# A decoder layer on one core: an order of their own for the steps that only make keys

## The diff under test

The 18 steps without values get a function `keys_step` of their own on three engines. On TensorE both projections come first, then one decay product, the query sums, the other decay product and the grams. On ScalarE both taps follow the SiLUs directly, then the copy of the query sums, then all exponents. On VectorE the convolution of block 3 moves from the start of the next step into the step itself, behind that of block 2, and the decayed grams go between the two preparations of decay rows for the next step. SyncE and GpSimd keep their order. One line more goes into step 0 of the other kind: its convolution of block 3 is already done.

```diff
 ScalarE
+            def keys_step(k):
+                kp = back(k)
+                if exists(kp):
+                    silu_kq(kp, 2)
+                    squares(kp)
+                    silu_kq(kp, 3)
+                tap(k, 2)
+                tap(k, 3)
+                if exists(kp):
+                    query_sums(kp)
+                for n in units_of(None, k):
+                    exponents(n)
...
 VectorE
+            def keys_step(k):
+                for b in (2, 3):
+                    for m in (1, 2, 3):
+                        conv(k, b, m)
+                ahead = units_of(None, (k[0], k[1] + 1)) if k[1] + 1 < len(AT_STEP) else range(0)
+                for n in ahead[:1]:
+                    decay_rows(n)
+                if exists(back(k)):
+                    decayed_grams(back(k))
+                for n in ahead[1:]:
+                    decay_rows(n)
+                if k[1] == 14:
+                    lane_scales((0, 0))
+                if k[1] == 2:
+                    ternary_scales()
+                if k[1] in (3, 5):
+                    ternary(0, k[1] // 4)
+                if k[1] in (15, 17):
+                    ternary(1, k[1] // 16)
...
-                if exists(back(k)):
+                if exists(back(k)) and not begins(v):
                     for m in (1, 2, 3):
                         conv(back(k), 3, m)
...
 TensorE
+            def keys_step(k):
+                units = units_of(None, k)
+                project(k, 2, XK, "ld_xk")
+                project(k, 3, XK, "ld_xk")
+                for n in units[:1]:
+                    decays(n)
+                chain_free(None, k)
+                if exists(back(k)):
+                    query_sums(back(k))
+                for n in units[1:]:
+                    decays(n)
+                if exists(back(k)):
+                    grams(None, k)
```

More of the change, by code:

```diff
@@ L809, in query_sums @@
                 A_.activation(QS[s], psQ, ACT.Copy).then_inc(S["qs_ev"], 1)
+            def keys_step(k):
[10 more added lines that the diff above has]
+                    exponents(n)
             def step(v, k):
-                w, kp = (None if v is None else back(v)), back(k)
+                if v is None:
+                    keys_step(k)
+                    return
+                w, kp = back(v), back(k)
                 if begins(v):
@@ L838, in step @@
                     silu_v(v, 1)
-                units = units_of(v, k)
-                for n in units[:1]:
-                    exponents(n)
                 if exists(k):
                     tap(k, 3)
-                for n in units[1:]:
-                    exponents(n)
             schedule(act, step)
@@ L1095, in step @@
                     lane_scales(back(k, 14))
[L1097 to L1106, removed]
             schedule(dve, step)
@@ L1397, in step @@
                     off_diagonal(v)
-                if exists(back(k)) and v is not None:
+                if exists(back(k)):
                     query_sums(back(k))
@@ L1408, in step @@
                     project(k, 2, XK, "ld_xk")
[L1409 to L1412, removed]
                 if exists(w):
@@ L1418, in step @@
                     project(k, 3, XK, "ld_xk")
-                for n in units[1:]:
-                    decays(n)
             schedule(pe, step)
```

## The computation

```python
q = _l2norm(_causal_conv_silu(x @ Wq, qcw, qcb))   # 16 heads of 128
k = _l2norm(_causal_conv_silu(x @ Wk, kcw, kcb))
v = _causal_conv_silu(x @ Wv, vcw, vcb)            # 16 heads of 256
alpha, beta = sigmoid(x @ Wa), sigmoid(x @ Wb)
def step(state, inp):                              # over 64 tokens
    state = state * at
    err = vt - einsum('bhkv,bhk->bhv', state, kt)
    state = state + bt * einsum('bhk,bhv->bhkv', kt, err)
    ot = einsum('bhkv,bhk->bhv', state, qt)
```

## The kernel as it stood

| | |
|---|---|
| time, median of 3 (lowest, highest) | 2353.35 us (2348.67, 2357.3) |
| the profiled execution: its own time, its span | 2356.54 us, 2354.8 us |
| busy: TensorE matmul, VectorE, ScalarE, GpSimd | 90%, 79%, 65%, 41% of the span |
| chain that ended last, by engine | PE 73%, ACT 12%, issue 6%, DVE 5% |

### Its profile

How to read it: one execution, slowest core, us unless ns; L and a number is a source line. 1 busy time by engine, 2 the same in 40 slices (tenths; PEclk the granted TensorE clock), 3 DMA queues, 4 the chain that set the end, 5 groups by cost and what they waited for, 6 DMA issues and landing times.

```text
span 2354.8 us, 61496 instructions
## 1 busy us (share of the span) xinstructions
PE 2118.6 (90%) x23576; PEld 1360.6 (58%) x23576; DVE 1858.8 (79%) x2942; ACT 1537.9 (65%) x2881; POOL 960.7 (41%) x1312
## 2 busy tenths in 40 slices
PE   2478679999999999999999999999888889999998
PEld 2233246655665665565666556556555567777776
DVE  6876578989889888888988989988765476666665
ACT  3476657777777777777777777777656355555554
POOL 1004553825528255382653826538370112222222
PEclk9989899999999999999999999999999999999999
DMA  8646543242333324324333332433321110111100
GB/s 292 184 93 145 123 112 89 69 112 82 96 94 99 88 71 119 90 74 114 89 87 93 101 96 71 113 88 80 99 75 48 51 33 24 34 34 32 35 18 19
DMA packets 374258, 204.17 MB, mean 87 GB/s; under 512 B 304464, under 2 KB 329808, under 8 KB 372048
## 3 DMA queue, kind: packets, MB, share of 16 engines
q1 hardware_dynamic: 373968, 200.23, 30.9%
HBM read 128.06 MB, written 72.09 MB: 85 GB/s over the span
## 4 chain that ended last, share of the span: by engine, by line
PE 73%; ACT 12%; issue 6%; DVE 5%; DMA 2%; SPq 1%; POOL 0%; ACTq 0%; DVEq 0%; POOLq 0%
PE PS L1290 22%; PE PS L1304 14%; PE PS L1368 6%; PE PS L1383 5%; ACT XN L795 4%; PE PS L1529 4%; PE PS L1341 3%; ACT Y L772 3%; PE PS L1272 3%; PE PS L1458 3%; PE PS L1491 3%; PE PS L1519 2%; PE PS L1325 2%; PE PS L1332 2%; PE PS L1477 2%
## 5 line engine op out<-in xcount | busy, mean ns | idle before, releaser
L1030 DVE SCALAR_TENSOR_TENSOR Y<-PS,CW,Y 128x504 f32<-128x504 f32 (+2 forms) x1536 | 1115.4, 732 | 254.2 <-ACT Y L765 220.8
L765 ACT ACTIVATE Y<-PS,CW 128x512 f32<-128x512 f32 x512 | 396.0, 773 | 347.5 <-PE PS L1290 343.2
L1304 PE MATMUL PS<-WOS,XN 128*128 128x256 f16 x3072 | 379.1, 273 | 4.1 <-DVE XN L1045 3.1
L1304 PEld LDWEIGHTS PS<-WOS,XN 128*128 128x128 f16 x3072 | 301.1, 98 | 97.4 <-DVE XN L1045 6.5
L1290 PE MATMUL PS<-XK,WH 128*128 128x512 f16 x1024 | 308.6, 383 | 10.6 <-issue 8.5
L1290 PE MATMUL PS<-XV,WH 128*128 128x512 f16 x1024 | 310.3, 385 | 1.9 <-DMA XV<-XHD 1.9
L595 POOL TENSOR_SCALAR KD<-SCR 128x32 f32<-128x32 f32 x16 | 8.1, 507 | 723.0 <-DMA SCR<-PGD 723.0
L620 POOL TENSOR_TENSOR SCR<-SCR 128x31 f32<-128x31 f32 (+15 forms) x496 | 286.3, 577 | 38.8
L617 POOL TENSOR_TENSOR SCR<-SCR 128x31 f32<-128x31 f32 (+15 forms) x496 | 264.8, 534 | 38.9
L795 ACT ACTIVATE XN<-PS,KN 128x256 f32<-128x256 f32 x512 | 212.2, 465 | 16.3 <-PE PS L1304 16.3
L1045 DVE TENSOR_TENSOR XN<-Y,XN 128x512 f16<-128x512 f32 x256 | 202.7, 792 | 10.9 <-ACT Y L772 10.9
(11 more groups left out here) (143 smaller groups left out, 3205.4 us busy)
## 6 DMA issues: line engine op xcount, KB each, us to landing
PGD<-SCR SPq DMA_DIRECT2D x128, 256.0 KB, 2.1
SCR<-PGD SPq DMA_DIRECT2D x128, 256.0 KB, 3.2
EQD<-XN SPq DMA_DIRECT2D x32, 512.0 KB, 4.1
SCR<-EQD SPq DMA_DIRECT2D x128, 128.0 KB, 2.6
SCR<-QND SPq DMA_DIRECT2D x128, 128.0 KB, 3.1
SCR<-in_wall SPq DMA_DIRECT2D x8, 1024.0 KB, 6.6
SCR<-PGD SPq DMA_DIRECT2D x64, 128.0 KB, 2.8
ED<-SCR SPq DMA_DIRECT2D x16, 512.0 KB, 2.8
```

The costliest lines, as they stand in the source:

```text
L765: A_.activation(Y[:, b, :], PJ[b][:, :], ACT.Identity, scale=CW[:, h[1] % NH, cw0 + 3:cw0 + 4], bias=CW[:, h[1] % NH, cw0 + 4:cw0 + 5]).th ...
L1030: V_.scalar_tensor_tensor(yv[:, :, m:T], pv[:, :, 0:T - m], CW[:, h[1] % NH, cw0 + 3 - m:cw0 + 4 - m], yv[:, :, m:T], ALU.mult, ALU.add).t ...
L1304: ins = mm(VWB[:, E * i:E * i + E], VHL[:, vk, n, P * a:P * a + P], WOS[:, wk, 2 * (w[1] % NH) + n, :], start=(t == 0), stop=(t == 5))
```

## On the chip

Faster: a run takes 1.5% less time than it did.

| | before | after |
|---|---|---|
| time, median of 4 | 2351.07 us | 2316.16 us |
| lowest, highest | 2348.67, 2357.3 | 2313.97, 2320.41 |
| ratio (95% interval) | | 0.985 (0.9824 to 0.9875) |
| span of the profiled execution | 2354.8 us | 2312.2 us |

The kernel is 34.9 us faster. The busy times hardly moved: TensorE 2099.2 us after 2118.6, ScalarE 1534.7 after 1537.9, with as many instructions. So the gain is waiting that went away.

The account below looks back on a forecast made before the run. No engine alone bounded the keys-only steps; a ring of waits did. Two-unit steps were to save 28 us and one-unit steps 8, with tail and value steps unchanged: 36 us off, 2317 us, range 2304 to 2334.

Parts of the forecast that it names:

- the forecast's mechanism: In the keys-only steps at the start, waiting goes and each step approaches the time of its busiest engine.
- the two-unit steps: Ten keys-only steps with two decay units each: from 12.2 to 9.4 us a step, 28 us saved.
- the one-unit steps: Five keys-only steps with one decay unit each: from 10.0 to 8.3 us a step, 8 us saved.
- the tail: End of the keys-only stage: stays, with next rows loaded behind stores and lane results stored and loaded back; no saving.
- The floors of the engines: Least time of a two-unit step by engine: ScalarE 8.5 us, TensorE 9.5, SyncE's queue about 8.
- modelled ends that overlap: TensorE's 9.5 us in a two-unit step rests on modelled ends, which overlap a little.
- 5.09 us for two stores: SyncE's queue in a two-unit step: 5.09 us for two stores, an estimated 3 for three shorter issues, about 8 together.
- steps of 13 us: Rival: SyncE's in-order queue makes two-unit steps wait for stores and last 13 us, about 2361 us; chance of slower 0.02.
- one ring: Keys-only steps: TensorE's query sums wait for the square, VectorE's convolution for a tap, ScalarE's exponents and taps for TensorE.

## Looking back

### Why the prediction was right

The forecast was 2317 us, 36 less than the 2353.35 us then on record; the kernel took 2316.16 us, a ratio of 0.985 (0.9824 to 0.9875) to the kernel before. The gain is in the keys-only steps: their first value step starts at 283.2 us instead of 320.2, 37.0 us earlier.

**The main cause.** Before, no engine was full over a whole step (TensorE was busy for 45.98 of 59 us, ScalarE for 40.93), because each stood in its order behind something that another had not done. With the new orders of all three, TensorE works through a two-unit step (one with two decay units) without a gap worth the name: it is busy for 25.48 of 26 us from 205 to 231 us. Most such steps last 8.6 us where they had lasted 11.2 to 12.9. That TensorE is the limit was shown from both sides. With every table load of ScalarE taken out the step stayed 8.57 us. With 0.86 us of TensorE's work taken out (the mask products) it fell to 8.0 us, which is ScalarE's own sum. So the forecast's mechanism, that a step approaches its busiest engine, held.

**The terms.** For the two-unit steps I forecast 28 us, from 12.2 to 9.4 us a step; measured were 32.3 us, the mean step 8.97 us, with one long exception of 13.5 us. For the one-unit steps I forecast 8 us from 8.3 us a step; measured were 8.7 us from 8.23. I left the tail, from step 16 to the first value step, as it was, and it grew by 3.0 us; the stage also starts 1.0 us later. Together 37.0 us. That the sum came within 1 us is partly luck: the steps gave 5.0 us more than forecast, and 4.0 us were lost where the forecast had nothing. The rest of the kernel, from the first value step to the end, took 2034.6 us before and 2029.0 after, and 2028.1 to 2038.9 in the traces of all the kernels, so no part of the gain is shown there.

**What was weak in the argument.** The floors of the engines were too high: 9.5 us for TensorE, where a step of 8.57 us has all its work. ScalarE's 8.5 us were high too; measured were 8.0. Two errors made that. The busy time came from a stretch of 59 us (223 to 282 us), and was scaled by a step of 12.2 us; but the steps in it averaged 11.9 us, and it holds the work of five steps: 45.98 / 5 = 9.2 us for TensorE and 40.93 / 5 = 8.2 for ScalarE, for which the forecast had 8.5. The rest is the clock. The stretch had a granted clock of 0.94, and in two of the five steps it was 0.80 or 0.81 over 6 us. A record of a decay product took 667 ns on average there and 607 ns in the kernel after, one of a mask product 430 and 379 ns. With eight and four of them in a step that is an estimated 0.7 us, which leaves 8.5.

The forecast put TensorE's excess down to modelled ends that overlap. They are modelled: the twelve matmuls of both projections start every 0.217 us (216.87 to 219.47 us), while one is listed with 0.38. The Trainium skill has this in "Perfetto Trace Analysis", section "Tensor Engine Instruction": the profiler estimates a matmul's end instead of observing it; the trace agrees. But the busy time counts an overlap once (it was 26.00 of 26 us without the table loads), so this explains little of the excess.

SyncE's "5.09 us for two stores" was a misread row: the timeline merges two issues and the wait between them. Before, the second store waited for the second exponent, which stood behind a tap; with the exponents together the same two stores take 1.7 us. The fear of steps of 13 us came true once, in step 9, though not by SyncE's issue time: a load of 1 MB stands ahead of the stores, the store that ScalarE waited for took 7.58 us from its issue, and the wait was 4.8 us. With that load cut in eight the step took 10.1 us instead of 13.5, so the load is most of it; what holds the rest is open.

**The strongest misjudgement was silent.** The text spoke of one ring and of each reordering as if it opened part of it. The parts don't add. TensorE's order alone made the kernel 2.2% slower (2403.26 us), VectorE's alone 1.0% (2375.77 us), TensorE's with ScalarE's 1.6% (2388.2 us); TensorE's with VectorE's made it 0.3% faster (2348.05 us). ScalarE's, with one copy left in its old place, made it 1.6% slower. The reason is what an engine's old order keeps from the others. The grams now end TensorE's step, so VectorE's decayed grams must not stand ahead of the second convolution, for which TensorE's next projection waits. With TensorE and ScalarE new VectorE stood 41.8 us in 7 times for the grams from 170 to 280 us. With TensorE alone, ScalarE's copy of the query sums was in the ring too (it waited 43.5 us in 8 times). With TensorE and ScalarE new and only the decayed grams moved behind the second convolution, the kernel took 2336.99 us, a ratio of 0.9921 (0.9901 to 0.9942).

**The tail.** The load of the next group's rows stands in SyncE's order behind two stores and a spill. The last projection matmul of step 15 started at 236.39 us, but the load was issued at 247.74: TensorE stood for 9.24 us for these rows, and ScalarE 8.5 us for projection 2 of step 16. With that load put ahead of the stores the tail took 27.0 us instead of 38.2, and the kernel 2309.21 us, 0.979 (0.9761 to 0.9819) of the time before.

### What to carry to other kernels

Engines that run in program order and hand buffers round in a ring have to be reordered together: here the part of TensorE alone cost 2.2%, that of VectorE 1.0%, that of ScalarE (with one copy left in place) 1.6%, and all three together gained 1.5%. Before pricing such a change, write down for every engine what its first blocked instruction keeps from starting, and follow it through the other engines' lists, the transfer queue's too.

Once the ring is open, the step costs its fullest engine. Read that engine's need from a stretch of whole steps and at the clock that it will have: a floor scaled from a stretch at 0.94 came out at 9.5 us here, and the step took 8.57. Look next at what is issued in order and has nothing to do with the ring: moving one load ahead of the stores in SyncE's list took 11.2 us off the tail here, nearly a third of what the whole change gave.

### What the runs showed that I had not expected

Table loads were free where TensorE had 0.56 us more to do in a step than ScalarE. Two loads of 1.28 us stand in each two-unit step of 8.57 us, and without them it was still 8.57 us. A switch cost no more than the load: the exponents end at 217.29 us, the load starts at 217.30 and the SiLU at 218.60. The Trainium skill, "ScalarE: Activation LUTs", section "What ACT_TABLE_LOAD costs", adds a drain of about 1380 ns to each switch; the trace shows none here.

The granted clock went with the waits. From 150 to 235 us it was 0.90 in the kernel before and 1.00 with all three orders. From 170 to 280 us it was 0.92 before and 0.83 with TensorE's order alone. In the kernel after it fell where TensorE had stood 9.24 us for the rows: the next projection matmuls start every 0.43 us (252.71, 253.14) instead of every 0.217, the level of 1.2 GHz instead of 2.4. So an order that makes TensorE wait can also make its products slower; how much of the 2.2% that is was not tried.
